# Layer 1 of a four-layer Flamingo block: scores from two heads' keys over 32 rows of TensorE, and normalized rows made by ACT

### What is the reference?

```python
# x: (2, 1024, 256), ctx: (2, 154, 256), side and mask: (2, 1024, 154)
xn = (x - mean(x)) / sqrt(var(x) + 1e-5)          # per token
q, k, v = heads(xn @ wq + bq), heads(ctx @ wk + bk), heads(ctx @ wv + bv)
logits = einsum('bhqd,bhkd->bhqk', q, k) / 4      # 16 heads of 16
attn = softmax(logits + (1 - mask) * -1e9) * side # per head
out = merge(einsum('bhqk,bhkd->bhqd', attn, v)) @ wo + bo
x = x + tanh(g_xattn[1]) * out
```

### Which lines change?

The scores of one tile are made by eight matmuls in place of six: each takes 32 rows, which hold two heads, and 2 x 154 columns. They come in groups of 3, 3 and 2, into the same three banks, and neighbours in a group use different 32-row groups. The third group stands behind the first two products of the tile before. The key tensor is two heads wide. VectorE empties each bank with one instruction of 308 columns, as before with the mask. GpSimd makes a further value, -mean x root, and ACT makes the normalized rows as root * x + value; for the first two tiles between the last two hidden stages of layer 0, and for later ones at the head of each tile's turn in ACT's order.

```diff
+        pairm = sb("pairm", [P, 2])
...
-        KBD = W[:, w_end:w_end + 4928].rearrange("p (c b h s) -> p c b h s", c=DK, b=B, h=HC)
+        KBD = W[:, w_end:w_end + 4 * 2 * S2].rearrange("p (c b h s) -> p c b h s", c=DK, b=B, h=2)
...
+        SCORES = [[(0, 0), (0, 1), (0, 2)], [(0, 3), (1, 0), (1, 1)], [(1, 2), (1, 3)]]
+
+        def bank_left(i, g, k):
+
+            if g:
+                return 8 * i + 3 * (g - 1) + k + 1
+            return 8 * (i - 1) + (6 + k if k < 2 else 5) + 1
...
-                pool.tensor_tensor(RSTD[:, at:at + w], VT[:, at:at + w], mhalf[:, 0:w], ALU.pow).then_inc(ra_ready, 1)
+                if l == 1:
+
+                    st.then(pool.tensor_tensor(RSTD[:, at:at + w], VT[:, at:at + w], mhalf[:, 0:w], ALU.pow))
+                    pool.tensor_scalar(VT[:, at:at + w], MV[:, at:at + w, 0], RSTD[:, at:at + 1], -1.0, ALU.mult,
+                                       ALU.mult).then_inc(ra_ready, 1)
...
-                    def scores(i, c):
-                        if c == 0:
+                    def scores(i, g):
+                        if g == 0:
                             wait(pe, q_ready, i + 1)
-                        for g in range(3):
-                            n = min(3, HC - 3 * g)
-                            wait(pe, l_ready, 6 * i + 3 * c + g - 2)
-                            pe.matmul(ps[2 + g][:, 0:n * S2], qT[:, i % 2, c, :],
-                                      KBD[:, c, i // NTB, 3 * g:3 * g + n, :].rearrange("p h s -> p (h s)"),
-                                      start=True, stop=True).then_inc(s_done, 1)
+                        for k, (c, r) in enumerate(SCORES[g]):
+                            wait(pe, l_ready, bank_left(i, g, k))
+                            m = pe.matmul(ps[2 + k][:, 0:2 * S2], qT[32 * r:32 * (r + 1), i % 2, c, :],
+                                          KBD[32 * r:32 * (r + 1), c, i // NTB, :, :].rearrange("p h s -> p (h s)"),
+                                          start=True, stop=True)
+                        m.then_inc(s_done, 1)
...
                         product(i, 0)
                         product(i, 1)
+                        if i + 1 < NT:
+                            scores(i + 1, 2)
...
+                    def norm(i):
+                        act.wait_ge(ra_ready, C0[1] + i + 1)
+                        wait(act, t_done, C0[1] + i - 1 if i > 1 else 0)
+                        act.activation(xn[:, i % 2, :], X[:, i, :], ACT.Identity, bias=VT[:, i:i + 1],
+                                       scale=RSTD[:, i:i + 1]).then_inc(xn_ready, 1)
                     queries(0)
                     queries(1)
                     expo(0, 0)
                     expo(0, 1)
                     for i in range(NT):
+                        if i + 2 < NT:
+                            norm(i + 2)
                         copy(i, 1)
...
-                    def norm_1(i):
-                        v.wait_ge(ra_ready, C0[1] + i + 1)
-                        wait(v, t_done, C0[1] + i - 1 if i > 1 else 0)
-                        v.tensor_scalar(xn[:, i % 2, :], X[:, i, :], MV[:, i, 0:1], RSTD[:, i:i + 1], ALU.subtract,
-                                        ALU.mult).then_inc(xn_ready, 1)
...
-                        for g in range(3):
-                            n = min(3, HC - 3 * g)
-                            wait(v, s_done, 6 * i + 3 * c + g + 1)
+                        wait(v, s_done, 3 * i + g + 1)
+                        for k, (c, r) in enumerate(SCORES[g]):
+                            h = c * HC + 2 * r
                             v.scalar_tensor_tensor(
-                                PR[:, u, c * HC + 3 * g:c * HC + 3 * g + n, :],
-                                ps[2 + g][:, 0:n * S2].rearrange("p (h s) -> p h s", h=n), 0.25,
-                                neg[:, u, :].unsqueeze(1).to_broadcast([P, n, S2]), ALU.mult, ALU.add).then_inc(l_ready, 1)
+                                PR[:, u, h:h + 2, :],
+                                ps[2 + k][:, 0:2 * S2].rearrange("p (h s) -> p h s", h=2), 0.25,
+                                neg[:, u, :].unsqueeze(1).to_broadcast([P, 2, S2]), ALU.mult, ALU.add).then_inc(l_ready, 1)
...
                         if i + 1 < NT:
+                            logits(i + 1, 1)
                             maxima(i + 1, 0)
-                            logits(i + 1, 1)
+                            logits(i + 1, 2)
```

More of the change, by code:

```diff
@@ L430, in rstd_a @@
                 st.then(pool.tensor_scalar(VT[:, at:at + w], MV[:, at:at + w, 1], 1e-5, None, ALU.add))
-                pool.tensor_tensor(RSTD[:, at:at + w], VT[:, at:at + w], mhalf[:, 0:w], ALU.pow).then_inc(ra_ready, 1)
+                if l == 1:
+                    st.then(pool.tensor_tensor(RSTD[:, at:at + w], VT[:, at:at + w], mhalf[:, 0:w], ALU.pow))
+                    pool.tensor_scalar(VT[:, at:at + w], MV[:, at:at + w, 0], RSTD[:, at:at + 1], -1.0, ALU.mult,
+                                       ALU.mult).then_inc(ra_ready, 1)
+                else:
+                    pool.tensor_tensor(RSTD[:, at:at + w], VT[:, at:at + w], mhalf[:, 0:w], ALU.pow).then_inc(ra_ready, 1)
             def rstd_g(l, n, at, w):
@@ L470, in mask @@
                         wait(pool, side_in[u], 32 * (i // 2 + 1))
-                        wait(pool, l_ready, 6 * (i - 1))
+                        wait(pool, l_ready, 8 * (i - 1))
                         pool.tensor_scalar(neg[:, u, :], msk[:, u, :], 1.0, NEG, ALU.subtract,
@@ L813, in _ @@
                     scores(0, 1)
+                    scores(0, 2)
                     for i in range(NT):
@@ L1115, in _ @@
                 if l and NL[l - 1]:
-                    for i in range(ETILES[l - 1] - NL[l - 1] + 1, ETILES[l - 1]):
-                        hidden_rows(l - 1, i)
+                    hidden_rows(l - 1, ETILES[l - 1] - 2)
+                    if l == 1:
+                        for i in range(2):
+                            act.wait_ge(ra_ready, C0[1] + i + 1)
+                            act.activation(xn[:, i, :], X[:, i, :], ACT.Identity, bias=VT[:, i:i + 1],
+                                           scale=RSTD[:, i:i + 1]).then_inc(xn_ready, 1)
+                    hidden_rows(l - 1, ETILES[l - 1] - 1)
                 n = NS[l] + SLOT_TILES
@@ L1152, in queries @@
                         wait(act, q_done, i + 1)
-                        wait(act, s_done, 6 * (i - 1))
+                        wait(act, s_done, 3 * (i - 1))
                         for c in range(DK):
@@ L1354, in _ @@
                                           ctxT[:, k, b, P:S2].unsqueeze(1).to_broadcast([P, 4, KR])).then_inc(last_keys, 1)
+                    then(v.tensor_reduce(pairm[:, :], headm[:, :].rearrange("p (r h) -> p h r", h=2), AX.X, ALU.add))
                     v.wait_ge(set_act, 2)
@@ L1358, in _ @@
                             v.tensor_tensor(KBD[:, c, b, :, :],
-                                            kT[:, c, b * S2:(b + 1) * S2].unsqueeze(1).to_broadcast([P, HC, S2]),
-                                            headm[:, :].unsqueeze(2).to_broadcast([P, HC, S2]), ALU.mult).then_inc(set_v, 1)
+                                            kT[:, c, b * S2:(b + 1) * S2].unsqueeze(1).to_broadcast([P, 2, S2]),
+                                            pairm[:, :].unsqueeze(2).to_broadcast([P, 2, S2]), ALU.mult).then_inc(set_v, 1)
                     v.wait_ge(set_pe, 4)
@@ L1386, in turned_x, with logits @@
                         v.tensor_copy(xT[:, i % 2, :, :].rearrange("p k n -> p (k n)"), ps[5][:, 0:D]).then_inc(xT_ready, 1)
-                    def logits(i, c):
+                    def logits(i, g):
                         u = i % 2
-                        if c == 0:
+                        if g == 0:
                             wait(v, neg_ready, i + 1)
                             wait(v, pt_done, 5 * (i - 1))
-                        for g in range(3):
-                            n = min(3, HC - 3 * g)
-                            wait(v, s_done, 6 * i + 3 * c + g + 1)
+                        wait(v, s_done, 3 * i + g + 1)
+                        for k, (c, r) in enumerate(SCORES[g]):
+                            h = c * HC + 2 * r
                             v.scalar_tensor_tensor(
-                                PR[:, u, c * HC + 3 * g:c * HC + 3 * g + n, :],
-                                ps[2 + g][:, 0:n * S2].rearrange("p (h s) -> p h s", h=n), 0.25,
-                                neg[:, u, :].unsqueeze(1).to_broadcast([P, n, S2]), ALU.mult, ALU.add).then_inc(l_ready, 1)
+                                PR[:, u, h:h + 2, :],
+                                ps[2 + k][:, 0:2 * S2].rearrange("p (h s) -> p h s", h=2), 0.25,
+                                neg[:, u, :].unsqueeze(1).to_broadcast([P, 2, S2]), ALU.mult, ALU.add).then_inc(l_ready, 1)
                     def maxima(i, c):
                         u = i % 2
```

(14 more changed lines are left out.)

### What did one profiled run look like?

How to read it: one execution, slowest core, us unless ns; L and a number is a source line. 1 busy time by engine, 2 the same in 40 slices (tenths; PEclk the granted TensorE clock), 3 DMA queues, 4 the chain that set the end, 5 groups by cost and what they waited for, 6 DMA issues and landing times.

```text
span 1834.4 us, 31737 instructions
## 1 busy us (share of the span) xinstructions
PE 1698.5 (93%) x11266; PEld 1543.1 (84%) x11266; DVE 856.7 (47%) x1858; ACT 479.1 (26%) x1536; POOL 653.9 (36%) x650
## 2 busy tenths in 40 slices
PE   7999999999899998599996799999999999998994
PEld 5898999999677777499996688898999998898993
DVE  4343222222587886545553543443333334574443
ACT  2421111111455554011110221322223222322321
POOL 3101333333376665134453211003333332305662
PEclk9999999999998999599998898999999999899997
DMA  8052222222710000222233600242222227203446
GB/s 314 24 221 62 36 39 38 35 39 39 285 30 25 29 29 27 78 41 47 47 53 90 267 12 18 93 161 58 36 36 41 36 33 272 88 27 67 70 72 164
DMA packets 74085, 145.62 MB, mean 79 GB/s; under 512 B 9659, under 2 KB 62191, under 8 KB 69071
## 3 DMA queue, kind: packets, MB, share of 16 engines
q0 software_dynamic: 32144, 45.93, 14.5%
q1 hardware_dynamic: 41791, 97.67, 14.1%
HBM read 101.76 MB, written 41.81 MB: 78 GB/s over the span
## 4 chain that ended last, share of the span: by engine, by line
PE 85%; DVE 7%; DMA 3%; issue 2%; ACT 2%; POOL 1%; SPq 0%; DVEq 0%; POOLq 0%; ACTq 0%
PE ps L612 34%; PE ps L626 29%; PE ps L765 3%; PE ps L736 3%; PE ps L1037 2%; PE ps L1028 2%; PE ps L751 2%; PE ps L579 1%; PE ps L594 1%; DVE W L1411 1%; PE ps L801 1%; DVE xn L1380 1%; PE ps L930 1%; PE ps L933 1%; PE ps L726 1%
## 5 line engine op out<-in xcount | busy, mean ns | idle before, releaser
L626 PE MATMUL ps<-W,misc 128*128 (+1 forms) x2200 | 505.0, 381 | 5.2 <-ACT misc L1101 3.5
L626 PEld LDWEIGHTS ps<-W,misc 128*128 128x128 f32 x2200 | 406.8, 191 | 56.2 <-ACT misc L1101 5.1
L549 POOL DMA_INDIRECT y_rows<-tiles,idx x127 | 208.5, 1642 | 471.3 <-DVE tiles L1769 464.2
L612 PEld LDWEIGHTS ps<-xT,X 128*128 128x128 f32 x2496 | 292.1, 193 | 11.8 <-issue 8.0
L1101 ACT ACTIVATE misc<-ps,b1T 128x128 f32<-128x128 f32 x660 | 182.5, 379 | 453.9 <-PE ps L612 453.9
L612 PE MATMUL ps<-xT,X 128*128 128x128 f32 x2496 | 293.1, 276 | 6.8 <-issue 6.8
L535 POOL DMA_INDIRECT tiles<-xn_rows,idx x137 | 139.3, 1017 | 273.2 <-DVEq L1736 194.8
L612 PEld LDWEIGHTS ps<-xT,W 128*128 128x128 f32 x1872 | 223.9, 194 | 8.3 <-issue 4.5
L612 PE MATMUL ps<-xT,W 128*128 128x128 f32 x1872 | 224.8, 277 | 3.4 <-issue 3.3
L1746 DVE COPY X<-W 128x2048 f32 x78 | 103.3, 1324 | 227.8 <-PE ps L612 227.8
L612 PE MATMUL ps<-arena,W 128*128 128x128 f32 x1280 | 157.3, 282 | 1.4 <-issue 1.4
(11 more groups left out here) (277 smaller groups left out, 1967.3 us busy)
## 6 DMA issues: line engine op xcount, KB each, us to landing
W<-in_w SPq DMA_DIRECT2D x18, 2048.0 KB, 17.4
W<-in_w SPq DMA_DIRECT2D x8, 1536.0 KB, 18.9
W<-in_w SPq DMA_DIRECT2D x9, 1024.0 KB, 17.7
y_rows<-X SPq DMA_DIRECT2D x64, 128.0 KB, 1.9
X<-y_rows SPq DMA_DIRECT2D x16, 512.0 KB, 7.1
xn_rows<-W SPq DMA_DIRECT2D x24, 256.0 KB, 2.1
tiles<-xn_rows,idx POOLq DMA_INDIRECT x137, 2.8
y_rows<-zb POOLq DMA_DIRECT2D x1, 2176.0 KB, 11.2
```

The source lines that it names most:

```text
L549: pool.indirect_dma_start(y_rows[0:ROWS_ALL, :], bass.IndirectOffsetOnAxis(ap=idx[:, j:j + 1].bitcast(U32), axis=0), ysl[u], None, compute ...
L612: m = pe.matmul(ps[2 * u + c // 4][:, c % 4 * P:(c % 4 + 1) * P], w1[l][j % 2][:, at:at + P] if is_slot(l, i) else W[:, E * WSIZE[l] + at: ...
L626: m = pe.matmul(ps[4 + 2 * bank_set(l, i)][:, 0:D], hT[l][:, i % 2, c * P:(c + 1) * P], W[:, bass.ds(e * WSIZE[l] + (DK * UP[l] + c * D), D)],
```

### How fast was the old version?

| | |
|---|---|
| median of 3 runs | 1843.33 us (1838.05 to 1849.37) |
| the profiled execution: time, span | 1836.31 us, 1834.4 us |
| TensorE granted clock, mean | 0.955 |
| busy share of the span: TensorE, VectorE, ACT, GpSimd | 93%, 47%, 26%, 36% |
| 500 to 550 us, in layer 1's attention: TensorE, VectorE, ACT, GpSimd busy | 48.16, 40.22, 28.52, 37.97 us of 50 |

### What was expected?

TensorE's work in program order, with one loop through VectorE, was taken to bound layer 1's attention. Saving 1.4 us per tile, 21 us over 15 tiles, and about 2 us at the head gave 1820 us, range 1798 to 1838.

### Faster or slower?

The kernel now needs 3.2% more time.

The changed kernel takes 1904.87 us in the median of 4 runs (1898.3 to 1919.19), the kernel before in the same comparison 1846.35 us: a ratio of 1.0324, 95% interval 1.0242 to 1.0406. It is slower, where faster had been forecast. The profiled execution spans 1896.2 us against 1834.4 us, and TensorE's mean granted clock is 0.910 against 0.955.

The account below looks back on a forecast made before the run.

Parts of the forecast that it names:

- TensorE's program order bounds the stage: Layer 1's attention: TensorE's work in program order, with one loop through VectorE, sets the 15.3 us per row tile.
- Neighbouring 32-row matmuls overlap: Scores: the second record of one matmul overlaps only the first of the next; 4.1 us per tile becomes about 2.8.
- The wait for the normalized rows goes, 0.8 us: Before the turn of x: ACT has the rows ready in VectorE's place, so TensorE's 0.78 us wait per tile goes.
- The sum per tile, 1.4 us less: Layer 1's attention: 0.8 us from scores plus 0.8 from normalization, less about 0.2 of new waits; 21 us over 15 tiles.
- Head 2 us shorter: Head of the stage: about 2 us saved, as the key tensor, taking 5.50 us before, has a quarter of its size.
- The granted clock, which the sum left as it was: TensorE's clock: falls only in gaps, if row-form matmuls do not overlap and six switches per tile each drain over 0.3 us.
- a slower kernel: Whole kernel slower by over 1%, chance 0.06; 1865 us without overlap, with draining switches and the clock falling in gaps.

Follow-up runs that it names:

- ACT's rows alone: Kernel before with only the normalization changed (GpSimd's further value, normalized rows made by ACT), six score matmuls over 128 rows kept: 1847.62 us, ratio 0.9999.
- the 32-row filler: Changed kernel plus four useless 308-column matmuls per tile over 32 rows, in the first and second score groups: 2009.19 us, ratio 1.0871.

### Why was the prediction wrong?

The main cause is TensorE's granted clock in layer 1's attention: in the profiled executions it was 0.96 over the stage before and 0.69 after, the stage grew from 244.43 to 298.16 us, and that is 53.7 of the 61.8 us by which the span grew. The forecast's sum had no term for the clock. What lowers it is that each score matmul now spans 32 of the array's 128 rows. With the new order, banks, evacuations and ACT's rows all kept and the score matmuls put back on 128 rows, the kernel took 1855.64 us instead of 1904.87 us, with a clock of 0.95 instead of 0.72 from 500 to 720 us. With four useless 128-row matmuls per tile added to the changed kernel it took 1857.23 us; with the same four over 32 rows, 2009.19 us.

Point by point:

- **TensorE's program order bounds the stage: right.** At half clock TensorE was busy 25.00 of 25.00 us from 650 to 675 us, and a tile took 23.3 us.
- **Neighbouring 32-row matmuls overlap: right, by more than counted.** I took 4/6 of the old time for a group of three, less switches, 0.8 us per tile. At full clock three took 0.79 to 1.04 us where three took 2.24 us, and the three groups of a tile 0.79 + 1.04 + 0.79 = 2.62 us where its two groups took 2 x 2.24 = 4.48 us: 1.9 us. The Trainium skill (TensorE: Matmul & The Clock Gate, section "Measured speedup vs the span model") has 3.07 times for four tiles of 32 rows. Here the fastest group of three streams 924 columns in 0.79 us against 1,232 in 2.24 us, 0.85 against 1.82 ns a column, 2.1 times: the same direction, and less.
- **The wait for the normalized rows goes, 0.8 us: half right.** It went from 0.78 to 0.44 us in the changed kernel, now for ACT, and VectorE's wait to copy ahead of the products costs 0.65 us where it was 0.35 us. With ACT's rows alone the time stood at 1847.62 us, ratio 0.9999 (0.9958 to 1.0041), so no gain from that part is measured.
- **The sum per tile, 1.4 us less: nearly right at full clock, in part by luck.** There a tile took 14.2 us instead of 15.4 us, 1.2 us less, but by the rows above the scores gave 1.9 us for 0.8, and the wait for the normalized rows 0.3 us for 0.8. Only four of the 13 tiles after the first turn at 490.99 us took under 15 us.
- **Head 2 us shorter: wrong.** VectorE makes the smaller key tensor in 1.65 us where it took 5.50 us, but the turn of tile 2's rows waits 5.0 us for ACT, which makes tile 0's exponentials first, and starts at 490.99 instead of 485.04 us.
- **The granted clock, which the sum left as it was: wrong, and this is the step that failed.** The forecast let the clock fall only in gaps, if the 32-row matmuls did not overlap and each switch of form drained TensorE, and gave a slower kernel a chance of 0.06. The matmuls did overlap. The clock first fell at the head, in the wait for ACT, but with 128-row score matmuls behind the same wait (4.9 us) it was back at 1.00 by 500 us, and with 32-row ones it stayed at 0.50 up to 512 us, with TensorE busy for all of 492 to 512 us. From 500 to 720 us TensorE was idle for 12.1 us with 32 rows and for 13.2 us with 128, at 0.72 and 0.95.

Two rivals were tested. One was that shorter scores as such leave TensorE too little to do: with five 128-row matmuls in place of the eight 32-row ones (part of the scores left out), about as much TensorE time, the clock from 500 to 720 us was 0.91 and the one run took 1834.59 us, so that falls as far as one run shows. The other was that only the 32-row form itself does harm, by its switches: with only two 128-row score matmuls of full width per tile and no 32-row one (most of the scores left out), the clock was 0.72 as in the changed kernel, and the time 1867.75 us, though TensorE had far fewer columns of scores to stream. What the slow kernels share is score matmuls that use little of the array; that the clock follows this is the reading that these runs leave, and they do not show by what measure. The Trainium skill (TensorE: Matmul & The Clock Gate, section "What's actually happening") says that a monitor "sets K/N based on how busy the PE has been recently". The trace agrees only if busy isn't read as the profile's busy share: at 25.00 us of 25.00 the clock stood at 0.50, and with the 32-row filler at 220.00 of 220.00 it was 0.51. The measurement decides.

Open: the exact quantity that the clock follows (rows times columns of a tile's score matmuls doesn't order the 32-row filler and the two 128-row matmuls rightly), and why ACT's rows alone gain nothing that can be measured. That the changed order over 128 rows is 0.86% slower than before is explained in part: in the profiled executions its span was 15.7 us longer, and 7.1 us of that lay at the head (the turn of tile 2's rows at 492.10 instead of 485.04 us, after the wait for ACT) and 4.5 us in the stage behind it (248.94 for 244.43 us).

### What carries over to other kernels?

On a stage that TensorE bounds, packing small matmuls into 32-row groups can shorten TensorE's work at full clock and still lose, when the stage's clock is then not granted: read the granted clock of the stage, not the mean of the program, before and after. Here a busy share of 100% went with half clock (25.00 of 25.00 us at 0.50). A short trial with useless full-row matmuls showed that the clock was the price, and gave back 47.6 us. But the fair comparison is with the kernel before the packing, which was still faster.

### What did the runs show of the hardware that was not expected?

- Three fp32 matmuls on different 32-row groups, two records each, took 0.79 us together at full clock for 924 columns; I had expected the second record of one to overlap only the first of the next.
- Four matmuls of 308 columns per tile, on 128 rows or on 32, decided between a clock of 0.93 and 0.51 from 500 to 720 us, and between 1857.23 and 2009.19 us.
- In the changed kernel the clock stayed at half for long stretches without any idle time on TensorE (0.50 from 650 to 675 us, and with the 32-row filler 0.51 from 500 to 720 us). In the kernel before it fell once between 500 and 690 us, at about 555 us, and was back at full some ten us later.
